# Second block's q and k split, stored and loaded in two pairs; threshold marks on GpSimd; first tile's half copied from PSUM

**Trace summary.** The page is one execution under the profiler, slowest core; times in us unless marked ns, Lnnn a source line. Parts: engine busy times, 40 slices in busy tenths (PEclk is TensorE's granted clock), DMA queues, the critical chain, the costliest instruction groups (busy, mean ns, idle before and its releaser), DMA issues. The chain is left out here.

```text
span 9960.4 us, 118118 instructions
## 1 busy us (share of the span) xinstructions
PE 6379.5 (64%) x30080; PEld 3879.7 (39%) x30080; DVE 7548.3 (76%) x17492; ACT 6028.8 (61%) x11888; POOL 2246.9 (23%) x1615
## 2 busy tenths in 40 slices
PE   5665766566666575566756657566675666666666
PEld 3444244341444423344234442344423444144441
DVE  7886678766788667788758887588776887678876
ACT  4665666556566565556646666465665665656656
POOL 2331033210223102222022320232202331032310
PEclk7787878678778787777877779777787787877778
DMA  0001100001000110000100001000010000100001
GB/s 24 5 5 41 43 4 9 2 36 48 4 5 5 42 41 4 5 5 2 68 17 5 5 2 68 17 5 5 2 68 17 5 6 26 55 6 5 5 20 54
DMA packets 99505, 198.41 MB, mean 20 GB/s; under 512 B 7552, under 2 KB 24320, under 8 KB 98560
## 3 DMA queue, kind: packets, MB, share of 16 engines
q1 hardware_dynamic: 98688, 189.50, 5.4%
HBM read 113.98 MB, written 75.50 MB: 19 GB/s over the span
## 5 line engine op out<-in xcount | busy, mean ns | idle before, releaser
L703 ACT ACTIVATE sign<-big,guess 128x256 bf16<-128x256 f32 (+6 forms) x2688 | 2188.7, 820 | 237.7 <-DVE guess L1052 224.2
L483 PE MATMUL banks<-kT,qT 128*128 128x512 f32 (+3 forms) x3072 | 1527.8, 630 | 895.8 <-DVE big L990 678.6
L516 PE MATMUL banks<-v,probT 128*128 128x64 f32 x9216 | 1322.5, 298 | 629.4 <-ACT probT L730 629.4
L894 POOL TENSOR_TENSOR big<-big 128x384 f32<-128x384 f32 (+5 forms) x768 | 1544.3, 2045 | 340.2 <-ACT big L718 340.2
L516 PEld LDWEIGHTS banks<-v,probT 128*128 128x128 f32 x9216 | 1294.8, 219 | 699.7 <-ACT probT L730 492.9
L1313 DVE TENSOR_REDUCE nmax<-banks 128x1 f32<-128x1024 f32 x1024 | 1216.1, 1215 | 294.5 <-PE banks L613 287.8
L800 ACT ACTIVATE big<-banks,nmax 128x1024 f32<-128x1024 f32 x1024 | 1128.8, 1114 | 232.6 <-PE banks L626 186.5
L483 PEld LDWEIGHTS banks<-kT,qT 128*128 128x128 f32 x3072 | 629.3, 238 | 1524.0 <-DVE big L990 859.9
L730 ACT ACTIVATE probT<-banks 128x512 f32<-128x512 f32 (+3 forms) x1536 | 687.5, 487 | 774.8 <-PE banks L503 773.7
L1190 DVE SCALAR_TENSOR_TENSOR big<-big,thr 128x128 f32<-128x128 f32 (+7 forms) x1024 | 1087.8, 1069 | 84.3 <-ACT big L710 45.0
L443 PE MATMUL banks<-xnT,w 128*128 128x512 f32 x1536 | 823.7, 698 | 422.9 <-DVE big L990 415.4
(11 more groups left out here) (128 smaller groups left out, 8138.3 us busy)
## 6 DMA issues: line engine op xcount, KB each, us to landing
q_stack<-big SPq DMA_DIRECT2D x128, 256.0 KB, 2.6
k_stack<-big SPq DMA_DIRECT2D x128, 256.0 KB, 3.0
big<-q_stack SPq DMA_DIRECT2D x128, 256.0 KB
big<-k_stack SPq DMA_DIRECT2D x128, 256.0 KB
w<-in_w SPq DMA_DIRECT2D x32, 832.0 KB, 4.5
x_in<-in_x SPq DMA_DIRECT2D x8, 1024.0 KB, 7.7
wo<-in_wo SPq DMA_DIRECT2D x32, 256.0 KB, 2.7
out<-acc SPq DMA_DIRECT2D x8, 1024.0 KB, 5.4
```

What stands on the lines that cost most here:

```text
L483: nc.tensor.matmul(score[s_slot(*use)][:, a:e], qT[:, h // 2, i * P:(i + 1) * P], kT[:, h % 2, a:e], start=True, stop=(e < n))
L516: last = nc.tensor.matmul(pv[j % 2][:, i * DH:(i + 1) * DH], probT[:, i % 2, m, :], v1[:, j // GH % 2, m, :], start=(m == 0), stop=(m == i))
L703: nc.scalar.activation(sign[:, n % 2, 0:(i + 1) * P], xs(j, i), ACT.Sign, bias=guess[:, j % 2, m, i:i + 1], accum_out=signs[:, j % 2, m, i ...
L894: nc.gpsimd.tensor_tensor(tile(rest, i), xs(j, i), tile(rest, i), ALU.subtract).then_inc(z_done, 1)
```

**Old kernel.**

| | before |
|---|---|
| median of three runs | 9952.11 us (9942.56 to 9954.87) |
| profiled execution: time / span | 9962.16 / 9960.4 us |
| VectorE busy | 7548.3 us (76%) |
| TensorE busy | 6379.5 us (64%) |
| ScalarE busy | 6028.8 us (61%) |
| GpSimd busy | 2246.9 us (23%) |
| relu that marks the values (L718, ScalarE) | 768 of 871 ns, 606.6 us |
| first-tile mark on GpSimd (L884) | 128 of 1144 ns, 146.5 us |

**Task.**

```python
# first block, on layernorm(x): 16 query heads, 4 key heads, width 64
scores = einsum('bhqd,bhkd->bhqk', rope(q), rope(k)) / sqrt(64)   # causal mask
threshold = top_k(scores, 64)[..., -1:]
weights = softmax(where(scores < threshold, -1e30, scores))
x = x + (weights @ v) @ Wo.T
# second block, on layernorm(x): 16 heads, width 16, no mask
attn = softmax(einsum('bqd,bkd->bkq', q, k) / sqrt(256))
z = l2norm((attn @ v) @ Wo); z = gelu(l2norm(z @ Wff))
x = x + z
```

**Change tried.** Three parts.

1. Marks: ScalarE's relu with the scale 2^27 is gone. GpSimd makes, for every tile, a mark of -3e38 where the score is over the limit, and adds the score; before it did so for tile 1 alone and took the relu's result off for the others. VectorE's operation for `lift` and one operation of `choose` go, and the reduction into `thr` moves behind `good`.
2. First tile: the 64 rows of tile 0 that go into `firsts` are copied from the PSUM bank right behind its scores, in every head, in place of a copy out of SBUF later.
3. Second block: the units are taken in the order q0, k0, q1, k1. Each is split in all its four steps before the next. The first pair is stored, then the first two chunks are loaded, and the second pair is stored behind them; the second pair's parts lie in other buffers.

```diff
+UNITS = [(u % 2) * (N_RAW // 2) + u // 2 for u in range(N_RAW)]
+PAIR = N_RAW // 2
-        parts = big[:, 0:6 * S].bitcast(BF16).rearrange("p (u a s) -> p u a s", a=PARTS, s=S)
+        pieces = [big[:, k * HALF:(k + 1) * HALF].bitcast(BF16) for k in range(PAIR * PARTS)]
+        pieces += [rope[:, k // 2, k % 2, :].bitcast(BF16) for k in range(4)]
+        pieces += [work[:, k * HALF:(k + 1) * HALF].bitcast(BF16) for k in range(2)]
...
+                store_parts(0)
+                sp.wait_ge(parts_stored, b * (16 * STORES) + 8 * STORES)
+                hold(sp)
+                load_chunk(0)
+                load_chunk(1)
+                store_parts(1)
+                sp.wait_ge(parts_stored, (b + 1) * (16 * STORES))
+                hold(sp)
+                for c in range(2, NCH):
+                    sp.wait_ge(filled2, b * (NCH * TILES2) + (c - 1) * TILES2 + ONE)
+                    hold(sp)
+                    load_chunk(c)
...
-                def lift_over(j):
-                    act.wait_ge(lift_ready, per_head(b, j) + 1)
-                    act.wait_ge(topz_done, b * (HEADS * LATER) + (j * LATER + TOPZ0))
-                    for i in range(FIRST + 1, ST):
-                        nc.scalar.activation(tile(rest, i), xs(j, i), ACT.Relu, bias=lift[:, j % 2, i:i + 1],
-                                             scale=LIFT).then_inc(over_ready, 1)
...
                 def take_off(j, some):
                     for i in some:
-                        n = j * (LATER - 1) + i - FIRST - 1
-                        pool.wait_ge(over_ready, b * (HEADS * (LATER - 1)) + (n + 1))
-                        nc.gpsimd.tensor_tensor(tile(rest, i), xs(j, i), tile(rest, i),
-                                                ALU.subtract).then_inc(z_done, 1)
+                        n = j * LATER + i - FIRST
+                        nc.gpsimd.tensor_scalar(tile(rest, i), xs(j, i), limit[:, j % 2, i:i + 1], REMOVED,
+                                                ALU.is_gt, ALU.mult).then_inc(over_ready, 1)
+                        pool.wait_ge(over_ready, b * (HEADS * LATER) + (n + 1))
+                        nc.gpsimd.tensor_tensor(tile(rest, i), tile(rest, i), xs(j, i),
+                                                ALU.add).then_inc(z_done, 1)
...
-                    nc.vector.tensor_scalar(xs(j, i), score[s_slot(*use)][:, 0:(i + 1) * P], 1.0, None, ALU.mult,
-                                            ALU.max, accum_out=rowmax[:, j % 2, i:i + 1]).then_inc(
-                                                freed[s_slot(*use)], 1)
-                def set_aside(j):
-                    taken(j, 0)
-                    nc.vector.tensor_copy(firsts[j % 2 * TOPK:(j % 2 + 1) * TOPK, :],
-                                          xs(j, 0)[TOPK:P, :]).then_inc(vec_step, 1)
-                    return step()
+                    op = nc.vector.tensor_scalar(xs(j, i), score[s_slot(*use)][:, 0:(i + 1) * P], 1.0, None, ALU.mult,
+                                                 ALU.max, accum_out=rowmax[:, j % 2, i:i + 1])
+                    if i > 0:
+                        op.then_inc(freed[s_slot(*use)], 1)
+                    else:
+                        nc.vector.tensor_copy(firsts[j % 2 * TOPK:(j % 2 + 1) * TOPK, :],
+                                              score[s_slot(*use)][TOPK:P, 0:P]).then_inc(freed[s_slot(*use)], 1)
...
-                    nc.vector.tensor_scalar(lift[:, p, LIFTED], guess[:, p, 2, LIFTED], LIFT, None,
-                                            ALU.mult).then_inc(lift_ready, 1)
-                    nc.vector.tensor_scalar(limit[:, p:p + 1], guess[:, p, 2, LT][:, 0:1], -1.0, None,
+                    nc.vector.tensor_scalar(limit[:, p, LT], guess[:, p, 2, LT], -1.0, None,
                                             ALU.mult).then_inc(limit_ready, 1)
...
-                    nc.vector.tensor_reduce(thr[:, p, LT], picked[:, :, :], AX.X, ALU.add).then_inc(vec_step, 1)
-                    dve.wait_ge(vec_step, step())
-                    nc.vector.scalar_tensor_tensor(out=picks[:, LIFTED], in0=thr[:, p, LIFTED], scalar=0.0,
-                                                   in1=picks[:, LIFTED], op0=ALU.is_gt,
-                                                   op1=ALU.mult).then_inc(vec_step, 1)
...
                     nc.vector.tensor_reduce(good[:, 0:1], good[:, LT], AX.X, ALU.add).then_inc(good_ready, 1)
-                    return steps[0]
+                    nc.vector.tensor_reduce(thr[:, p, LT], picked[:, :, :], AX.X, ALU.add).then_inc(vec_step, 1)
+                    return step()
...
-                for m in range(4):
-                    for u in range(N_RAW):
+                for u in range(N_RAW):
+                    dve.wait_ge(raw_ready, b * (N_RAW + 2) + (u + 1))
+                    for m in range(4):
...
```

More of the change, by code:

```diff
@@ L56 @@
 DAMPED = 0.85
-LIFT = 2.0 ** 27
 WINDOW = 16
@@ L184, in build @@
         found = sb("found", [1, ST], mybir.dt.int32)
-        limit = sb("limit", [P, 2])
-        lift = sb("lift", [P, 2, ST])
+        limit = sb("limit", [P, 2, ST])
         thr = sb("thr", [P, 2, ST])
@@ L196, in build, with part @@
         exp2 = big[:, 0:EXPS * S].rearrange("p (e s) -> p e s", s=S)
-        parts = big[:, 0:6 * S].bitcast(BF16).rearrange("p (u a s) -> p u a s", a=PARTS, s=S)
+        pieces = [big[:, k * HALF:(k + 1) * HALF].bitcast(BF16) for k in range(PAIR * PARTS)]
+        pieces += [rope[:, k // 2, k % 2, :].bitcast(BF16) for k in range(4)]
+        pieces += [work[:, k * HALF:(k + 1) * HALF].bitcast(BF16) for k in range(2)]
+        def part(u, a):
+            return pieces[u * PARTS + a]
         def stacked(at):
@@ L216, in build @@
         LT = slice(FIRST, ST)
-        LIFTED = slice(FIRST + 1, ST)
         quantile, inv_density, half_aim, rank0 = [search[:, n * ST:(n + 1) * ST] for n in range(4)]
@@ L273, in build @@
         over_ready = sem("over_ready")
-        mark_ready = sem("mark_ready")
         limit_ready = sem("limit_ready")
-        lift_ready = sem("lift_ready")
         z_done = sem("z_done")
@@ L390, in _, with store_parts, load_chunk @@
                 load_wo1(HKV - 1)
-                for a in range(PARTS):
-                    for u in range(N_RAW):
[L394 to L408, removed]
+                def store_parts(pair):
+                    for u in range(pair * PAIR, (pair + 1) * PAIR):
+                        first = UNITS[u] % (N_RAW // 2) * P
+                        for a in range(PARTS):
+                            sp.wait_ge(split_step, b * (4 * N_RAW) + (4 * u + SPLIT_AT[a] + 1) + ONE)
+                            hold(sp)
+                            if UNITS[u] < N_RAW // 2:
+                                for n in range(PARTS * a, min(PARTS * (a + 1), STACK)):
+                                    sp.dma_start(q_stack[n, first:first + P, :], part(u, a)).then_inc(parts_stored, 16)
+                            else:
+                                for n in range(a, STACK, PARTS):
+                                    sp.dma_start(k_stack[n, first:first + P, :], part(u, a)).then_inc(parts_stored, 16)
+                def load_chunk(c):
                     for h in range(CH):
@@ L584, in _ @@
                             last = nc.tensor.matmul(score[u % 2][:, n * HALF:(n + 1) * HALF],
-                                                    wqk2[:, c, u * P:(u + 1) * P],
+                                                    wqk2[:, c, UNITS[u] * P:(UNITS[u] + 1) * P],
                                                     xnT[:, c, n * HALF:(n + 1) * HALF],
@@ L761, in _ @@
                     if j < HEADS:
-                        lift_over(j)
                         count(j, 2)
@@ L773, in _ @@
                     nc.scalar.activation(raw[:, u, :], score[u % 2][:, :], ACT.Copy,
-                                         scale=SC2 if u < N_RAW // 2 else 1.0).then_inc(raw_ready, 1)
+                                         scale=SC2 if UNITS[u] < N_RAW // 2 else 1.0).then_inc(raw_ready, 1)
                     act.wait_ge(raw_ready, b * (N_RAW + 2) + (u + 1))
@@ L905, in _ @@
                     hold(pool)
-                    mark_first(j)
-                    take_off(j, range(FIRST + 1, ST))
+                    take_off(j, range(FIRST, ST))
                 pool.wait_ge(raw_ready, b * (N_RAW + 2) + N_RAW + 2)
@@ L989, in take_scores @@
                     dve.wait_ge(filled, s_use(b, *use) + 1)
-                    nc.vector.tensor_scalar(xs(j, i), score[s_slot(*use)][:, 0:(i + 1) * P], 1.0, None, ALU.mult,
-                                            ALU.max, accum_out=rowmax[:, j % 2, i:i + 1]).then_inc(
-                                                freed[s_slot(*use)], 1)
-                def set_aside(j):
-                    taken(j, 0)
-                    nc.vector.tensor_copy(firsts[j % 2 * TOPK:(j % 2 + 1) * TOPK, :],
```

(37 more changed lines are left out.)

**Forecast.** VectorE was taken to pace the first block, a split-store-load-matmul chain to begin the second. Gains of -120, -140 and -36 us against +192, +96 and +80 us came to about +70 us: 10,020 us, range 9,760 to 10,200.

**Outcome.** The edit saved 2.3% of the run time.

The median is 9718.76 us against 9953.49 us before: the ratio is 0.9772, 95% interval 0.9745 to 0.9798. That is 2.3% faster, where 0.7% slower was forecast with 9,760 us as the lower end of the range.

A forecast was written before the change was run, and what follows sets the result against it.

The forecast's parts named there:

- That VectorE paces the first block with hardly a gap, and that the relu's 607 us on ScalarE are worth nothing: First block: VectorE has hardly a gap in a head's turn and ScalarE waits for it, so the relu is off the path.
- The second block: Second block's start: half the bytes, complete some 14 us sooner, bring the first matmul about 15 us forward per sequence, -120 us.
- The copy into `firsts`: First block, VectorE: copied from the bank it no longer waits for GpSimd, -1.1 us in 128 heads, -140 us.
- The price of GpSimd's longer work: First block: VectorE's operations wait for GpSimd, +192 us for `nbias`, +96 us for `thr`, +80 us for masked products.
- the two dropped operations: First block, VectorE: two small operations no longer run, -36 us.
- the 80 that were allowed for: First block: masked products interfere more with GpSimd's longer work, an allowance of +80 us.
- That GpSimd ends before the last window is wanted: First block: GpSimd ends 26 to 33 us after the limit instead of 18, still before VectorE wants the last window.
- The way to the other side: Whole kernel: small operations hardly wait for GpSimd, only the gains stay, about 9,720 us; chance of faster 0.38.

**Why the prediction was wrong.**

The main cause of the outcome: copying the first tile's half from PSUM right behind its scores, and not later out of SBUF, takes that copy out of GpSimd's way, and by itself took 240 us off (ratio 0.9759, 0.9731 to 0.9786); splitting, storing and loading q and k in two pairs took off 146 us (0.9853, 0.9835 to 0.9872); the marks on GpSimd gave about 136 us of that back (9718.76 with them, 9582.74 without). The forecast had the first gain too small and the price of the marks too high.

- **That VectorE paces the first block with hardly a gap, and that the relu's 607 us on ScalarE are worth nothing:** right for the relu as far as the runs go, too strong on the gaps. With the marks alone ScalarE was relieved of the relu, and the kernel took 10015.78 us against 9949.02; no run took the relu away without the marks. But VectorE did wait in the kernel before: 303.3 us for ScalarE's sign counts (how many scores lie over a guess) and 115.5 us for TensorE's scores.
- **The second block, forecast at -120 us:** held in its mechanism, somewhat undersized. With the pairs alone the kernel took 9803.15 us, 146 less; first split to first maximum fell from 38.3 to 19.9 us in each sequence. In the first sequence of the whole change the needed pair was split 14.7 us sooner, about as forecast (14 us), and storing and loading it took 3.0 us less, where the forecast allowed about 1.
- **The copy into `firsts`, forecast at -140 us from a mean of 1.31 us:** right in sign and undersized by 100 us. The copy that it was held against, "as small", has one column and not 128. The mean mixed two cases: in the kernel before, 70 of 128 copies began inside an addition or subtraction of GpSimd and took 2.14 us, 58 did not and took 0.22. From the bank each takes 0.29, which gives 125 us. The rest came from waits that the sum left out: with the copy from the bank alone VectorE's wait for ScalarE's sign counts fell from 303.3 to 215.5 us and that for TensorE's scores from 115.5 to 76.4. TensorE's mean granted clock rose with it from 0.786 to 0.806. That a shorter pause of TensorE keeps its clock up, and that the clock shortens these waits, was not isolated by a run. Nor was the copy's earlier place in the turn separated from its source: in that kernel 99 of 128 copies met an idle GpSimd.
- **The price of GpSimd's longer work, forecast at +368 us, +332 with the two dropped operations:** this step failed most. Measured: +67 us for the marks alone, +136 us within the whole change. It took each operation of GpSimd for an equal obstacle. Sorted by what GpSimd was running when the operation began (its recorded spans are rough), the kernel after shows (mean us, calls in brackets; `nbias` is the bias of the exponentials, a masked product multiplies a tile of them by whether its score reaches the threshold, `thr` holds the thresholds):

| VectorE operation | GpSimd idle | in a mark (one operand) | in an addition (two operands) |
|---|---|---|---|
| `nbias`, 8 columns | 0.16 (50) | 0.15 (38) | 1.27 (40) |
| masked product, 1024 columns | 1.27 (21) | 1.27 (62) | 1.78 (45) |
| masked product, 768 columns | 1.01 (21) | 1.00 (49) | 1.89 (58) |
| copies into `thr`, 1 column, two together | 0.33 (31) | 0.33 (28) | 0.33 (5) |
| copy into `firsts`, 128 columns out of PSUM | 0.29 (28) | 0.29 (89) | 0.29 (11) |

  The additions hold `nbias` and the products, mostly to their end: all 40 calls of `nbias` ended within 0.03 us of the addition. Marks hold less: of 522 masked products that began in one, 50 were held, until 0.5 to 1.2 us after the mark began (marks last up to 4.7 us). The new time of GpSimd is 2359.5 us of marks, and the additions did not get more (1445.7 us, where subtractions and the first tile's additions took 1637.2). Spread out between marks they meet fewer masked products (287 of 1024 began in one, 474 before), which gain 110 us instead of losing the 80 that were allowed for. `nbias` cost 45 us, not 192, and the copies into `thr` nothing, not 96.
  That an operation with one operand holds nothing is not the rule. All 38 calls of `nbias` began about 1.6 us into a mark of 2.9 us. Where two one-operand operations were added to each head of the kernel before, 69 calls began in the last 0.7 us of one and were held to its end; and with the marks alone, 78 copies into `firsts` out of SBUF took 0.8 us in a mark and not 0.22.
  The Trainium skill, page "SBUF — State Buffer", section "Who interferes with whom", says that a VectorE instruction with two SBUF inputs contends with a GpSimd instruction that reads SBUF, that one in a two-port mode contends with GpSimd, and that "the other fully blocks". The additions agree (`nbias` ended at 552.17 us, the addition at 552.15). The marks read SBUF too, and `nbias` took 0.15 us in 38 of them, the masked product of 1024 columns 1.27 us in 62: there the measurement decides.
  The Trainium skill, page "VectorE: DVE Perf Modes", section "What auto-detection actually checks", ties the two-port mode to a source and a destination that are both in SBUF. By that rule a copy out of PSUM is not in this mode; the trace agrees, 0.29 us whatever GpSimd did. The copy of one column took 0.149 us as steadily.
- **That GpSimd ends before the last window is wanted:** held in the middle of a sequence and failed at its ends. (The windows are VectorE's searches of the tiles that GpSimd has marked.) GpSimd ended 28.4 to 31.2 us after the limit, within the forecast 26 to 33. But the first head of a sequence has no head before it and the last none behind it whose work fills the time, and VectorE reached their last window 28.6 and 30.8 us after the limit, waiting for GpSimd on the way: 8.3 us in the first and 7.4 in the last on average (1.9 and none before), 110 us more than before in the whole execution. In the kernel before it reached these windows 25.8 and 22.3 us after the limit, so the forecast end was already too late for them. Within the whole change the other items nearly cancel (149 us more for small operations, 108 less for the products, 43 less for the two that were dropped), so these waits are about what the marks cost in VectorE's time. TensorE's mean granted clock is 0.790 with the marks and 0.806 without; what that costs was not separated.
- **The way to the other side, 9,720 us if small operations hardly wait:** its time is the measured one, by luck, and its reason only half. The gains of the forecast alone come to 9,656 us, and with the 80 us for the products to 9,736; and the 9,720 us lay below the range, 9,760 to 10,200. Five small operations do wait, 149 us in all; larger gains beside a smaller price gave the same sum.

By the runs' medians the sum is: -146 us for the pairs, -220 us for the copy from the bank beside them (9803.15 to 9582.74), +136 us for the marks: -230 us. The runs come from several chips, whose medians of the kernel before lie between 9938.5 and 9953.5 us; by the ratios it is -146, -225 and +144 us, and the intervals leave nearly 50 us of play to each of the last two.

**What to carry to other kernels.**

When work moves to GpSimd, ask for each of VectorE's operations there what GpSimd runs when it begins: here additions held `nbias`, the masked products and the copy out of SBUF mostly to the addition's end (that copy took 2.14 us and not 0.22), marks held them for less time or not at all, and the copy out of PSUM took 0.29 us in either. A mean between its idle and its held time (1.31 us here) is two cases; look at both before pricing. Try the copy from PSUM where the data are still there; here it also came earlier in the turn, and the two were not told apart. A pipeline's slack is read at its first and last turn too. And a time taken off VectorE can be worth more than its length: 125 us less of one copy went with 127 us less of its waits for ScalarE and TensorE, and with a granted clock of 0.806 in place of 0.786.

**What was not expected of the hardware.**

- GpSimd's operation on one tensor and a column of scalars, with two arithmetic steps (compare, multiply), is slower than the addition of two tensors: 3.79 against 2.48 us for 1024 columns, 1.15 against 0.73 for 256, from its groups by shape after:

```profile
L890 POOL TENSOR_SCALAR big<-big,limit 128x1024 f32<-128x1024 f32 x16 | 60.7, 3793 | 0.0
...
L893 POOL TENSOR_TENSOR big<-big 128x1024 f32<-128x1024 f32 x16 | 39.7, 2480 | 1.3
...
L890 POOL TENSOR_SCALAR big<-big,limit 128x256 f32<-128x256 f32 x16 | 18.3, 1145 | 258.2 <-DVE limit L1101 258.2
...
L893 POOL TENSOR_TENSOR big<-big 128x256 f32<-128x256 f32 x16 | 11.6, 726 | 1.3
```

- An operation of 7 columns can cost 2 us. From the timeline after: of the two operations in front of it the first fell into the end of a mark and the second between the mark and the addition; they took 0.15 and 0.17 us. It met the addition that began 0.13 us before it, and ended with it:

```profile
500.43 3.71 POOL L890 TENSOR_SCALAR big<-big,limit 128x1024 f32<-128x1024 f32 x1
...
503.96 0.15 DVE L1056 SCALAR_TENSOR_TENSOR excess<-signs,search 128x7 f32<-128x7 f32 x1
504.14 0.17 DVE L1065 TENSOR_SCALAR change<-excess 128x7 f32<-128x7 f32 x1
504.22 2.36 POOL L893 TENSOR_TENSOR big<-big 128x1024 f32<-128x1024 f32 x1
504.35 2.26 DVE L1068 TENSOR_TENSOR change<-change,slope 128x7 f32<-128x7 f32 x1
```
